# Row buffers for the last two batches, pads cleared ahead of the last rows, a tile table with tiles on partitions, and four PSUM banks for the first maxima

## The chip, the cores and the metric

One core of a Trainium2 chip runs the whole program in one launch. The metric is device time in microseconds (us), the median of several runs; the lower the better. Beside the runs there is one execution that was taken with the hardware profiler, and all rows below are of that execution.

## The reference, cut to what matters

32 batches of 100 tokens with 256 features attend to a context of 1444 tokens each, with 16 heads of 16 features. Then every token goes to 3 of 12 experts (256 to 640 to 256).

```python
x = x + tanh(g_xattn[0]) * xattn(layernorm(x), ctx_2048, Wq, bq, Wk, bk, Wv, bv, Wo, bo)
x = x + tanh(g_ffn[0]) * ffn(layernorm(x), Wr, br, w1, b1, w2, b2, Wp1, bp1, Wp2, bp2)

# ffn
probs = softmax(x @ Wr + br)
top_vals, top_idx = top_k(probs, 3)
ew = softmax(top_vals)
for e in range(12):
    sel = top_idx == e
    mask, cnt = sel.any(-1), sel.sum()
    w_e = sum(where(sel, ew, 0)) / max(cnt, 1)
    h = relu(x @ w1[e] + b1[e]) @ w2[e] + b2[e]
    out = out + mask * (w_e * h)
phi = sigmoid(relu(mean(out, tokens) @ Wp1 + bp1) @ Wp2 + bp2)
out = out * (1 - 0.8 * (phi > 0.7))
```

## The kernel before

The program has two blocks, `attention` and `experts`; a block ends when all five engines have met at a barrier (the branch at L117).

*Attention* is a pipeline by hand. Every engine's program runs over slots `g` from -10 to 417; a batch has 12 slots (`NT`), one for each tile of 128 context tokens, and the `AT_...` constants say at which slot after its start a batch gets to a step. So the order of each engine's work is fixed by the text, and engines meet by semaphores only. In a slot TensorE (L948 on) makes four score products, four products for the row maxima (`maxes`, L983), the values of one tile (`values`, six products into the one bank `v_ps`), in every second slot the keys of four tiles (`keys_of`, six products of 512 columns into the one bank `k_ps`), the products with the probabilities, and "small jobs" which all share the bank `small_ps` and so run strictly one after the other (`SMALL_NO` counts them; a job waits until the one before has been read). For each batch first the maxima over all keys are taken (slots 6 to 17 of a batch), then the scores (slots 20 to 31) get their exponential on ScalarE.

The maxima go through two PSUM banks, `max_ps[m % 2]`: TensorE writes the m-th when VectorE has reduced the one two before it (L679). The two banks `score_ps` hold scores; the first are made in slot 20. VectorE also splits the keys into two parts (`k_hl`, L858, behind ScalarE's L603), from which SP and ScalarE send them to `k_stack`, and sets some buffers to zero in slots 5 and 7 (L662, L707 to L709).

After a batch's scores its post steps run, from slot `AT_POST` on: "ut" (transposes of the result), "at", "o" (the output product), x1, its statistics (POOL makes `rstd`), the normalized row `x_row` (L782), "xt" and "lg" (the router's logits), the three best experts, "px" (how many rows each expert has so far, from `counts`), and `row_of` (L900), the place of each token's row in its experts' regions of the DRAM tensor `xs` (`rows_by_expert`). Then POOL adds to `counts` (L525) and scatters the 100 rows of `x_row` three times by indirect DMAs (L527). There is one `x_row`, so L782 of a batch waits until the scatters of the batch before have landed.

*The passage* comes after the last batch: TensorE sums `counts` over the tokens (L1122), VectorE writes the row at which each expert's rows end into `table` (L920), SP and ScalarE read these and clear 128 rows behind each expert's rows (`clear_pads`, L303 to L313, six experts each), and VectorE makes the table of the 86 tiles (L915 to L945): for each tile its expert, its first row, and its column, for all tiles in each partition. SP waits for the clears at the end of its block (L435). Ahead of that SP has loaded all 12 experts' weights into `w_all`, the last two and `b2` after the last scores (L430 and above).

*Experts*: for each of the 86 tiles SP loads 128 rows (`x_t`, L1275, up to 5 ahead), TensorE transposes them and makes 20 products of 128 columns and 10 of 256, and POOL adds the result into DRAM at the tokens' rows.

## Time and profile before

| what | value |
|---|---|
| median of 3 runs | 2182.04 us (2180.07 to 2186.03) |
| profiled execution, its own time | 2192.74 us |
| its span, first to last instruction | 2190.7 us |
| mean granted TensorE clock | 0.982 |
| TensorE busy (products) | 2086.5 us, 95% |
| TensorE busy (weight loads) | 1848.2 us, 84% |
| VectorE busy | 1477.6 us, 67% |
| ScalarE busy | 1308.7 us, 60% |
| POOL busy | 802.0 us, 37% |
| experts' first row load issued | 1752.11 us |

The span is shorter than the execution's own time by what lies around the first and last instruction. A busy time of 95% is an average over stages; the rows below are of the two stretches in which TensorE is not full. A row of the timeline gives the start and the duration, the engine, the line of the program, the operation with its output and inputs, and in brackets how long the engine was idle before it and what released it.

### The profile page before, as it was taken

What the parts mean: (1) busy time and instruction counts of PE and PEld (TensorE: products, weight loads), DVE (VectorE), ACT (ScalarE), POOL (GpSimd) and SP (SyncE); (2) the same over time, 40 slices, a digit from 0 to 9 for tenths busy, and PEclk for the clock granted to TensorE, in tenths of its full rate; (3) what the DMA queues carried; (4) which work ended last, traced back from release to release, by engine and by line L of the source; (5) the groups of instructions that cost most, each with busy time, mean ns of one, the idle gap of its engine ahead of it and who ended that gap; (6) DMA issues with size and microseconds to landing.
All of it is one profiled execution on the core that took longest, in us unless ns stands there. A gap on an engine that the chain in (4) does not pass through costs nothing. (4 is left out here: it accounts for less than half of the span.)

```text
span 2190.7 us, 63880 instructions
## 1 busy us (share of the span) xinstructions
PE 2086.5 (95%) x24150; PEld 1848.2 (84%) x24150; DVE 1477.6 (67%) x3325; ACT 1308.7 (60%) x3073; POOL 802.0 (37%) x1187
## 2 busy tenths in 40 slices
PE   6999999999999999999999999999998499999995
PEld 4788888888888888888888888888887389999994
DVE  5877777777777777777777777777775433333333
ACT  2466666666666656656666565666665377777771
POOL 4333343333444333343333343433331223433331
PEclk9999999999999999999999999999999799999997
DMA  5555455555555555555555555555546634333334
GB/s 156 150 130 151 131 141 138 143 136 138 133 134 141 140 141 135 138 133 134 136 144 132 144 142 132 138 136 143 138 127 224 242 66 120 59 59 61 60 55 134
DMA packets 226734, 286.87 MB, mean 131 GB/s; under 512 B 83416, under 2 KB 152892, under 8 KB 226172
## 3 DMA queue, kind: packets, MB, share of 16 engines
q1 hardware_dynamic: 200940, 253.17, 43.0%
q0 software_dynamic: 18528, 21.64, 5.7%
q10 hardware_dynamic: 6960, 7.99, 1.2%
q8 instruction: 191, 3.13, 0.6%
q14 instruction: 115, 0.94, 0.1%
HBM read 100.74 MB, written 39.64 MB: 64 GB/s over the span
## 5 line engine op out<-in xcount | busy, mean ns | idle before, releaser
L679 DVE TENSOR_REDUCE max_part<-max_ps 100x1 f32<-100x512 f32 (+1 forms) x1536 | 992.1, 655 | 357.9 <-PE max_ps L983 327.7
L547 ACT ACTIVATE probs<-score_ps 128x400 f32<-128x400 f32 x1498 | 734.3, 504 | 413.7 <-PE score_ps L966 405.4
L983 PE MATMUL max_ps<-k_stack,q_stack 96*100 96x512 f32 (+1 forms) x1536 | 598.6, 390 | 19.5 <-DVE max_part L679 18.4
L966 PE MATMUL score_ps<-q_stack,k_stack 97*128 97x200 f32 (+1 forms) x2996 | 598.6, 282 | 3.4 <-ACT probs L547 1.8
L966 PEld LDWEIGHTS score_ps<-q_stack,k_stack 97*128 97x128 f32 (+1 forms) x2996 | 463.1, 183 | 69.4 <-issue 30.4
L476 POOL TENSOR_TENSOR ctx_hi<-ctx_raw,zero_col 128x256 fp32r<-128x256 f32 (+1 forms) x384 | 213.7, 588 | 622.9 <-PE v_ps L997 610.4
L1036 PE MATMUL pv_ps<-probs,v_ones 128*17 128x100 f32 x12288 | 303.3, 250 | 5.8 <-ACT pv_out L562 3.2
L1036 PEld LDWEIGHTS pv_ps<-probs,v_ones 128*17 128x17 f32 x12288 | 256.4, 98 | 51.8 <-issue 34.6
L983 PEld LDWEIGHTS max_ps<-k_stack,q_stack 96*100 96x100 f32 x1536 | 257.4, 168 | 33.3 <-DVE max_part L679 28.8
L481 POOL TENSOR_TENSOR ctx_lo<-ctx_raw,ctx_hi 128x256 fp32r<-128x256 f32 (+1 forms) x384 | 260.1, 710 | 7.5
L603 ACT ACTIVATE k_hl<-k_ps,bk_c 128x512 fp32r<-128x512 f32 (+1 forms) x192 | 127.4, 664 | 211.2 <-PE k_ps L1014 193.8
L1259 POOL DMA_INDIRECT results_by_token<-y_t,slot x86 | 145.7, 1694 | 260.2 <-DMA results_by_token<-y_t,slot 240.3
L997 PE MATMUL v_ps<-w_hi,ctx_hi 128*128 128x256 f32 (+1 forms) x768 | 218.2, 284 | 3.5 <-ACT v_ones L614 3.5
L997 PE MATMUL v_ps<-w_lo,ctx_hi 128*128 128x256 f32 (+1 forms) x768 | 216.8, 282 | 0.0
L997 PE MATMUL v_ps<-w_hi,ctx_lo 128*128 128x256 f32 (+1 forms) x768 | 216.3, 282 | 0.0
L1444 PEld LDWEIGHTS h_ps<-xT,w_c 128*128 128x128 f32 x1720 | 207.1, 193 | 6.1 <-issue 1.7
L1444 PE MATMUL h_ps<-xT,w_c 128*128 128x128 f32 x1720 | 207.7, 276 | 1.1 <-ACT xT L1315 0.6
L1327 ACT ACTIVATE hid<-h_ps,w_c 128x128 f32<-128x128 f32 x430 | 157.7, 368 | 71.0 <-PE h_ps L1444 43.9
L1455 PE MATMUL y_ps<-w_c,hid 128*128 128x256 f32 x860 | 199.7, 379 | 0.0
L1395 DVE SCALAR_TENSOR_TENSOR y_t<-y_ps,wexp,b_w 128x256 f32<-128x256 f32 x86 | 41.6, 484 | 221.6 <-PE y_ps L1455 219.0
L1455 PEld LDWEIGHTS y_ps<-w_c,hid 128*128 128x128 f32 x860 | 156.8, 190 | 17.8
L614 ACT ACTIVATE v_ones<-v_ps 128x256 f32<-128x256 f32 (+1 forms) x384 | 146.9, 383 | 35.5 <-PE v_ps L997 22.0
(196 smaller groups left out, 2530.6 us busy)
## 6 DMA issues: line engine op xcount, KB each, us to landing
k_stack<-k_hl SPq DMA_DIRECT2D x496, 128.0 KB, 2.6
ctx_raw<-in_ctxT SPq DMA_DIRECT2D x64, 512.0 KB, 4.5
k_stack<-k_hl SPq DMA_DIRECT2D x496, 64.0 KB, 2.2
k_stack<-k_hl SPq DMA_DIRECT2D x252, 105.0 KB, 2.4
w_all<-in_w SPq DMA_DIRECT2D x24, 640.0 KB
ctx_raw<-in_ctxT SPq DMA_DIRECT2D x32, 420.0 KB, 4.6
k_stack<-k_hl SPq DMA_DIRECT2D x252, 52.5 KB, 2.0
x_t<-rows_by_expert SPq DMA_DIRECT2D x86, 134.5 KB
```

What stands on the lines that cost most here:

```text
L476: ins = pool.tensor_tensor(ctx_hi[:, c % 2, k, cols], ctx_raw[:, k, cols], zero[:].broadcast_to([128, CW[j] // 2]), ALU.add)
L481: ins = pool.tensor_tensor(ctx_lo[:, c % 2, k, cols], ctx_raw[:, k, cols], ctx_hi[:, c % 2, k, cols].bitcast(F32), ALU.subtract)
L547: act.activation(probs[0:tw, n % PROBS, :], score_bank(n)[0:tw, 0:UH * SQ], ACT.Exp, scale=SCALE).then_inc(exp_done, 1)
L614: act.activation(v_ones[b % 2][0:TW[i], i, :, 0:HD], v_ps[0:TW[i], 0:D].rearrange("p (h d) -> p h d", h=NH), ACT.Copy).then_inc(v_read, 1)
L679: dve.tensor_reduce(max_part[b % 2][:, h, j:j + 1], max_ps[m % 2][0:SQ, 0:CW[j]], AX.X, ALU.max).then_inc(max_read, 1)
L966: ins = pe.matmul(score_bank(n)[0:TW[i], 2 * SQ * p:2 * SQ * (p + 1)], k_stack[b % 2][:, 2 * u + p, 128 * i:128 * i + TW[i]], q_stack[b % ...
L983: pe.matmul(max_ps[m % 2][0:SQ, 0:CW[j]], q_stack[b % 3][0:96, h // 2, SQ * (h % 2):SQ * (h % 2) + SQ], k_stack[b % 2][0:96, h // 2, k0[j] ...
L997: ins = pe.matmul(v_ps[0:tw, 0:D], c[:, (NC * b + i // TPC) % 2, k, keys], w[:, 1, k, :], start=(k == 0 and p == 0), stop=(k == KD - 1 and ...
L1036: ins = pe.matmul(pv_ps[32 * h:32 * h + VW, u * SQ:u * SQ + SQ], v_ones[b % 2][:, i, UH * u + h, :], probs[:, n % PROBS, h * SQ:h * SQ + S ...
L1327: act.activation(hid[t % 2][:, c, :], h_ps[c][:, 0:RT], ACT.Relu, bias=w1_c[t % 2][:, KD * FF + c:KD * FF + c + 1]).then_inc(h_relu, 1)
L1444: ins = pe.matmul(h_ps[c][:, 0:RT], w1_c[t % 2][:, k * FF + 128 * c:k * FF + 128 * c + 128], xT[:, k, :], start=(k == 0), stop=(k == KD - 1))
L1455: ins = pe.matmul(y_ps[(t - 1) % 2][:, 0:D], hid[(t - 1) % 2][:, m, :], w2_c[(t - 1) % 2][:, m, :], start=(m == 0), stop=(m == FM - 1))
```

## The change

Five things are changed.

- The last two batches have row buffers of their own (`last_rows`, in the room of `ctx_raw`). VectorE's `x_row` of these batches waits no longer for the scatter of the batch before; the wait stands at `row_of` now, in all batches.
- A new small job "pads" after the last product with probabilities sums the counts of the batches up to the last but one. From it VectorE writes where each expert's rows of these batches end, SP (nine experts) and ScalarE (three) clear 256 rows from there (`REGION` grows by 128 rows), and POOL's scatters of the last batch wait until all clears have landed.
- The table is made with a tile in each partition: columns of one element for each of 86 tiles, three products with the identity that turn them into a row, and one copy into `table`.
- The weights of experts 10 and 11 are loaded in the experts block, behind the first four row loads; tiles 10 and 11 wait for them.
- The first 56 maxima (`EARLY`) go through four banks, `max_ps` and `score_ps`; the first two scores wait until all of these have been read. Three groups of memsets go from slots 5 and 7 to slots 1 and 3.

```diff
+EARLY = UH * (AT_SCORE - AT_MAX)
+PAD_SLOT = NT * (B - 1) + AT_PV + 11
...
         def clear_pads(eng, some):
-            eng.wait_ge(pad_ready, 1)
+            eng.wait_ge(small_read, SMALL_NO["pads", 0] + 1)
+            eng.wait_ge(tail_consts, N_TAIL)
...
-                eng.dma_start(xs[bass.ds(row, RT), :].rearrange("(r p) d -> p r d", p=128),
-                              zero_rows.unsqueeze(1).broadcast_to([128, RT // 128, XW])).then_inc(cleared, 16)
+                eng.dma_start(xs[bass.ds(row, 2 * RT), :].rearrange("(r p) d -> p r d", p=128),
+                              zero_rows.unsqueeze(1).broadcast_to([128, 2, XW])).then_inc(cleared, 16)
+        def max_bank(m):
+            return (max_ps + score_ps)[m % 4] if m < EARLY else max_ps[m % 2]
+        def row_buf(b):
+            return x_row[:] if b < B - 2 else last_rows[b - (B - 2)]
...
-                    load_experts(range(10, NE))
                     sp.dma_start(b2_w[:, 0:NE, :], b2.partition_broadcast(128)).then_inc(experts_in, 16)
-            clear_pads(sp, range(0, NE, 2))
+                if g == PAD_SLOT:
+                    clear_pads(sp, range(0, 9))
...
                     pool.tensor_tensor(counts[:], counts[:], chosen[:], ALU.add).then_inc(counted, 1)
+                    if b == B - 1:
+                        pool.wait_ge(cleared, 16 * NE)
...
+                    if b == B - 1:
+                        clear_pads(act, range(9, NE))
...
+                if g == CONST_SLOT - 2:
+                    set_stack(1)
                 if g == CONST_SLOT + 2:
-                    set_stack(1)
                     set_ones(1)
-                if g == CONST_SLOT + 4:
+                if g == CONST_SLOT:
                     set_stack(2)
...
+                    if b == B - 1:
+                        dve.wait_ge(small_done, SMALL_NO["pads", 0] + 1)
+                        dve.tensor_tensor(table[0:1, 3 * TILES:], small_ps[0:1, 0:NE], base[0:1, :],
+                                          ALU.add).then_inc(small_read, 1)
...
-                    wait(dve, scattered, 16 * TOPK * b)
-                    dve.tensor_scalar(xn, x1[:], mv2[:, 0:1], rstd2[:, 0:1], ALU.subtract,
+                    if b < B - 2:
+                        wait(dve, scattered, 16 * TOPK * b)
+                    else:
+                        dve.wait_ge(tail_consts, N_TAIL)
+                    dve.tensor_scalar(row_buf(b)[:, 0:D], x1[:], mv2[:, 0:1], rstd2[:, 0:1], ALU.subtract,
...
+                    wait(dve, scattered, 16 * TOPK * b)
                     dve.tensor_copy(row_of[:], route[:]).then_inc(row_ready, 1)
...
+            dve.tensor_scalar(past[:, 0, :], ends, tile_no, None, ALU.is_le).then_inc(tail_own, 1)
+            step(dve.scalar_tensor_tensor(past[:, 1, :], ends, tile_no, ntiles, ALU.is_le, ALU.mult), 2)
+            step(dve.tensor_reduce(t_past, past, AX.X, ALU.add))
...
+            dve.wait_ge(table_done, 1)
+            step(dve.tensor_copy(table[0:1, 0:3 * TILES].rearrange("p (i t) -> p i t", i=3),
+                                 small_ps[0:1, 0:3 * 128].rearrange("p (i t) -> p i t", i=3)[:, :, 0:TILES]))
...
+                if n < 2:
+                    pe.wait_ge(max_read, EARLY)
...
-                wait(pe, max_read, m + 1 - 2)
+                wait(pe, max_read, m + 1 - (4 if m < EARLY else 2))
...
+                if kind == "pads":
+                    pe.wait_ge(counted, B)
+                    ins = pe.matmul(bank[0:SQ, 0:NE], ones[:], counts[:, 0:NE], start=True, stop=True)
...
+            pe.wait_ge(table_ready, 1)
+            for i in range(3):
+                ins = pe.matmul(small_ps[0:1, 128 * i:128 * i + 128], t_cols[:, i:i + 1], ident[:], start=True, stop=True)
+            ins.then_inc(table_done, 1)
...
+            for e in range(FIRST_EXPERTS, NE):
+                sp.dma_start(w_all[:, e, 0:KD * FF].rearrange("p (k f) -> p k f", k=KD), w1[e]).then_inc(late_in[e], 16)
+                sp.dma_start(w_all[:, e, KD * FF:WX], b1[e]).then_inc(late_in[e], 16)
+                sp.dma_start(w_all[:, e, WX:WW].rearrange("p (m d) -> p m d", m=FM), w2[e]).then_inc(late_in[e], 16)
...
+                if FIRST_EXPERTS <= t < NE:
+                    act.wait_ge(late_in[t], 16 * 3)
```

How this moves the instructions is seen at three places. The first is VectorE in slots 3 to 7, before (`k_hl` is the split of the keys, `max_part` a maximum):

```order
L858 SCALAR_TENSOR_TENSOR k_hl<-k_ps,bk_c,k_hl 128x512
...
L662 MEMSET q_stack 97x1600
L665 MEMSET v_ones 128x192
L667 MEMSET v_ones 128x272
L668 MEMSET v_ones 36x16
L858 SCALAR_TENSOR_TENSOR k_hl<-k_ps,bk_c,k_hl 128x512
L679 TENSOR_REDUCE max_part<-max_ps 100x1 x4
L883 TENSOR_SCALAR x_in<-x_in,mv,rstd 100x256
L662 MEMSET q_stack 97x1600
L707 MEMSET pv_ps 128x512
L708 MEMSET x_row 100x269
L709 MEMSET small 100x16
L679 TENSOR_REDUCE max_part<-max_ps 100x1 x4
```

and the same place of the changed kernel:

```order
L676 MEMSET q_stack 97x1600
L722 MEMSET pv_ps 128x512
L723 MEMSET x_row 100x269
L724 MEMSET small 100x16
L882 SCALAR_TENSOR_TENSOR k_hl<-k_ps,bk_c,k_hl 128x512
...
L679 MEMSET v_ones 128x192
L681 MEMSET v_ones 128x272
L682 MEMSET v_ones 36x16
L882 SCALAR_TENSOR_TENSOR k_hl<-k_ps,bk_c,k_hl 128x512
L693 TENSOR_REDUCE max_part<-max_ps 100x1 x2
L693 TENSOR_REDUCE max_part<-score_ps 100x1 x2
L907 TENSOR_SCALAR x_in<-x_in,mv,rstd 100x256
```

The memsets that stood between the first four maxima and the next four stand ahead of the split of the keys in slot 3, and of each four maxima two come out of the score banks.

The second place is VectorE in the last batch's post steps, before, with the semaphores that a row waits for:

```order
L717 RECIPROCAL inv_sum<-small_ps 100x16 [waits x1_stored,small_done]
...
L782 TENSOR_SCALAR x_row<-x,mv,rstd 100x256 [waits scattered,mv2_ready,rstd2_ready]
L732 TENSOR_TENSOR logits<-small_ps,br_b 100x12 [waits small_done]
...
L900 CAST row_of<-route 100x3 [waits dve_own]
L915 CAST ctx_raw<-ctx_raw 128x86 [waits pv_done,tail_consts]
```

and of the changed kernel (its buffer for the last rows lies in `ctx_raw`):

```order
L732 TENSOR_TENSOR table<-small_ps,base 1x12 [waits small_done]
L737 RECIPROCAL inv_sum<-small_ps 100x16 [waits x1_stored,small_done]
...
L806 TENSOR_SCALAR ctx_raw<-x,mv,rstd 100x256 [waits tail_consts,mv2_ready,rstd2_ready]
L752 TENSOR_TENSOR logits<-small_ps,br_b 100x12 [waits small_done]
...
L925 CAST row_of<-route 100x3 [waits scattered,dve_own]
L937 CAST ctx_raw<-ctx_raw 128x1 [waits pv_done,tail_consts]
```

The read of the pads' sums stands first, and the wait for `scattered` has gone from the normalized row to `row_of`.

The third place is SP from its load of `b2` to its first row load, before (the load of `table` into a register and the clear stand six times):

```order
L339 DMA w_all<-in_w 128x1280
L430 DMA b_w<-in_b 128x3072
L410 DMA after_attention<-x 100x256 [waits small_read]
L311 TENSOR_LOAD table [waits pad_ready]
...
L313 DMA rows_by_expert<-ctx_raw 128x269
...
L117 UNCONDITIONAL_BRANCH [waits res_cleared,experts_in,cleared,x1_stored]
...
L1275 DMA x_t<-rows_by_expert 128x269
```

and of the changed kernel (nine times):

```order
L439 DMA b_w<-in_b 128x3072 [waits max_done,score_done]
L313 TENSOR_LOAD table [waits tail_consts,small_read]
...
L315 DMA rows_by_expert<-ctx_raw 128x2x269
...
L420 DMA after_attention<-x 100x256 [waits small_read]
L119 UNCONDITIONAL_BRANCH [waits experts_in,res_cleared,x1_stored]
...
L1304 DMA x_t<-rows_by_expert 128x269
L1309 DMA w_all<-in_w 128x1280
```

The clears now stand ahead of the store of the last x1, SP's branch no longer waits for them, and the weights follow the first row loads.

## Rows read from the trace of the kernel before

**Rows 1.** Windows by stage: us, busy time of each engine, granted TensorE clock, DMA share, GB/s
```profile
core 0: us, PE busy (x) PEld busy (x) DVE busy (x) ACT busy (x) POOL busy (x), PEclk, DMA share, GB/s
...
45.00:50.00 5.00, 5.00 (x22) 4.66 (x23) 2.94 (x5) 0.96 (x3) 2.73 (x4) 0.60 0.57 131
...
60.00:80.00 20.00, 16.83 (x84) 12.54 (x84) 17.22 (x32) 4.35 (x11) 8.21 (x15) 1.00 0.68 183
...
200.00:1600.00 1400.00, 1387.95 (x17915) 1219.24 (x17914) 1088.15 (x2448) 852.33 (x2071) 548.19 (x891) 1.00 0.53 137
...
1700.00:1720.00 20.00, 16.18 (x330) 13.06 (x328) 5.97 (x28) 13.97 (x36) 2.38 (x4) 1.00 0.87 329
...
1800.00:2150.00 350.00, 350.00 (x2431) 330.39 (x2431) 123.82 (x302) 256.22 (x531) 128.75 (x77) 1.00 0.37 68
```

**Rows 2.** Waits from 25 to 85 us: us in total, times, longest us
```profile
DVE max_part L679 <- PE max_ps L983: 6.2, 9, 1.4
```

**Rows 3.** Window of VectorE alone, from its first to its 56th maximum
```profile
34.86:84.12 49.26, 41.96 (x75) 0.93 0.60 161
```

**Rows 4.** Timeline of VectorE at the start: start us, duration us
```profile
24.57 0.42 DVE L874 BATCH_NORM_STATS2 stats<-x_in 100x6 f32<-100x256 f32 x1
29.08 0.75 DVE L858 SCALAR_TENSOR_TENSOR k_hl<-k_ps,bk_c,k_hl 128x512 fp32r<-128x512 f32 x1 [4.09 <-ACT k_hl L603]
...
38.30 1.39 DVE L662 MEMSET q_stack<- 97x1600 f32 x1 [0.28 <-issue]
...
40.79 2.77 DVE L679 TENSOR_REDUCE max_part<-max_ps 100x1 f32<-100x512 f32 x4
```

**Rows 5.** Timeline of TensorE at the start
```profile
41.53 0.48 PE L983 MATMUL max_ps<-k_stack,q_stack 96*100 96x512 f32 x1 [2.44 <-DVE max_part L679]
...
83.33 0.45 PE L966 MATMUL score_ps<-q_stack,k_stack 97*128 97x200 f32 x2
```

**Rows 6.** Timeline of VectorE in the passage
```profile
1729.96 0.41 DVE L782 TENSOR_SCALAR x_row<-x,mv,rstd 100x256 f32<-100x256 f32 x1 [7.10 <-DMA rows_by_expert<-x_row,row_of]
...
1738.06 0.17 DVE L900 CAST row_of<-route 100x3 uint32<-100x3 f32 x1
...
1739.34 0.18 DVE L918 COPY probs<-small_ps 128x24 f32<-128x24 f32 x1 [0.77 <-PE small_ps L1122]
...
1739.77 0.17 DVE L920 CAST table<-probs 100x12 int32<-100x12 f32 x1
...
1741.46 1.23 DVE L928 TENSOR_TENSOR probs<-probs,ctx_raw 128x1032 f32<-128x1032 f32 x1
...
1749.17 0.17 DVE L945 TENSOR_TENSOR wexp<-probs 128x12 f32<-128x12 f32 x1
```

**Rows 7.** Timeline of SP's queue in the passage
```profile
1740.96 6.60 SPq L313 DMA_DIRECT2D rows_by_expert<-ctx_raw  x6
1752.11 16.21 SPq L1275 DMA_DIRECT2D x_t<-rows_by_expert  x9
```

**Rows 8.** Waits of SP's queue from 1690 to 1790 us
```profile
SPq L435 <- DMA rows_by_expert<-ctx_raw: 3.3, 1, 3.3
```

**Rows 9.** Timeline of POOL in the passage
```profile
1718.22 0.24 POOL L525 TENSOR_TENSOR counts<-counts,chosen 100x24 f32<-100x24 f32 x1
...
1721.31 0.99 POOL L527 DMA_INDIRECT rows_by_expert<-x_row,row_of  x1 [0.31 <-issue]
...
1723.22 0.57 POOL L491 TENSOR_TENSOR rstd<-rstd,half 100x1 f32<-100x1 f32 x1
1738.31 0.23 POOL L525 TENSOR_TENSOR counts<-counts,chosen 100x24 f32<-100x24 f32 x1 [14.52 <-DVE row_of L900]
...
1743.86 0.99 POOL L527 DMA_INDIRECT rows_by_expert<-x_row,row_of  x1 [0.30 <-issue]
```

**Rows 10.** Timeline of TensorE in the passage
```profile
1718.31 0.61 PE L1071 MATMUL small_ps<-ident,pv_out 128*100 128x128 f32 x4 [0.72 <-ACT pv_out L562]
...
1738.64 0.59 PE L1122 MATMUL small_ps<-counts,ctx_raw 100*128 100x24 f32 x2 [1.92 <-issue]
```

**Rows 11.** DMA issues of the whole span: engine, count, KB each, us to landing
```profile
results_by_token<-ctx_raw ACTq DMA_DIRECT2D x1, 3200.0 KB, 22.1
```

More of the change, by code:

```diff
@@ L163, in attention @@
         zero_rows, ones_wide = tail[:, 0:XW], tail[0:SQ, 272:400]
[L164 to L165 removed]
+        tile_no_i, tile_no = tail[:, 400:401].bitcast(I32), tail[:, 401:402]
+        last_rows = [tail[0:SQ, 404 + XW * i:404 + XW * (i + 1)] for i in range(2)]
         q_stack[1] = sb("q_stack1", [97, NP, 2 * SQ], F32R)
@@ L174, in attention @@
         room = probs[:].rearrange("p n q -> p (n q)")
[L175 to L179 removed]
+        totals, tmp, share, ntiles, ends = (room[:, 32 * i:32 * i + n] for i, n in enumerate((2 * NE, NE, NE, NE, NE)))
+        past = room[:, 160:160 + 2 * NE].rearrange("p (i e) -> p i e", i=2)
+        t_past = room[:, 192:194]
+        t_valid, t_offset = room[:, 194:195], room[:, 195:196]
+        t_cols = room[:, 196:199]
         x_in = sb("x_in", [SQ, D])
@@ L1180, in experts @@
         x_in = [sem(f"x_in{p}") for p in range(AHEAD)]
+        late_in = {e: sem(f"late_in{e}") for e in range(FIRST_EXPERTS, NE)}
         w1_ready = sem("w1_ready")
```

83 lines of the change are left out of this document (31 added, 52 removed).

## The prediction

> **What bounds the kernel now.** I read the windows by stage first. From 200 to 1600 us TensorE works 1387.95 of 1400 us, and from 1800 to 2150 us it works all 350 us, in both at the full granted clock of 2.4 GHz [rows 1]. The change leaves the instructions of these two stages as they are, so it can only pay at the start, and in the passage from attention to experts.
>
> *The start.* From 60 to 80 us VectorE is busy 17.22 us of 20 and TensorE 16.83 [rows 1]; neither is full. The waits tell why: over 25 to 85 us VectorE's maxima wait 6.2 us, in 9 pieces, for TensorE's products [rows 2], though TensorE has time to spare: with two banks it can't run ahead, so whenever it turns to a key projection VectorE has only two products in stock. VectorE alone, from its first maximum at 34.86 to its 56th at 84.12, is busy 41.96 of 49.26 us [rows 3]. In that stretch lie the four memsets at 38.30, of which the next maximum comes at 40.79 [rows 4]; meanwhile TensorE stands still for 2.44 us at 41.53 [rows 5], and from 45 to 50 us its granted clock averages 0.60 [rows 1], mostly the lower of its two levels, 1.2 GHz in place of 2.4. The first score product starts at 83.33 [rows 5].
>
> *The passage.* VectorE's timeline shows x_row of the last batch at 1729.96 after a wait of 7.10 us for the scatter of the batch before [rows 6], then row_of at 1738.06, then the table until 1749.34. The clears of the pads are issued from 1740.96 to 1747.56 [rows 7], and SP waits for them another 3.3 us [rows 8], to 1750.9. That is what ends the block: SP issues the first row load of the experts at 1752.11 [rows 7].
>
> **The change, part by part.**
>
> *Start.* The memsets of slot 7 go to slots 1 and 3. In slot 3 VectorE is idle from 24.99 (24.57 and 0.42) to 29.08, waiting 4.09 us for ScalarE [rows 4], so 2.5 us of memsets fit; were that cover gone, they would cost what they cost now. Out of the stretch go 2.49 us of them and 0.28 us before the first (its row's idle). With four banks TensorE can hold four products ready, against a key projection that now starves VectorE by at most 1.4 us at a time [rows 2]; so I let the 6.2 us of waits go. Together 9.0 us. Two things come back: the first two scores now wait until all 56 early maxima are read, where 83.33 lay 0.79 us before 84.12; and a few hand-offs stay, for the row-maximum product still waits for VectorE's last maximum of the batch; I allow 0.7 us. Forecast **-7.5 us** for the first score, and for all of TensorE's full stage after it. Ends: -2.8 (memsets alone) and -9.0. I take the value near the top because TensorE has the time: what VectorE must do in the stretch is 39.5 us, and TensorE needs less at full clock even now.
>
> *Passage, the chain of the last batch.* The new "pads" product waits for the counts of batch 30, which POOL adds from 1718.22 to 1718.46 [rows 9]. By its like, the totals product (counts end at 1738.54, product at 1738.64 [rows 10], VectorE reads at 1739.34 for 0.18 [rows 6]), the pads' rows are in the table 0.98 us later, at 1719.44. The transposes "ut" share the bank and wait for that read; they ran at 1718.31 [rows 10], so the chain starts **1.2 us later**. But x_row no longer waits for the scatter: rstd is ready at 1723.79 [rows 9], plus 1.2 and 0.06, 1725.05 in place of 1729.96. So row_of comes 4.9 us earlier, at 1733.15; it takes over the wait for the scatter of batch 30, which landed by 1729.9. POOL's counts end 0.49 us after row_of's start, as now [rows 6, 9]: 1733.64.
>
> *Passage, the clears.* From the table's write (1739.94) to SP's first issue it is 1.02 us, and six issues take 6.60 us, 1.25 apart [rows 6, 7]. Now nine stand on SP: 1719.44 + 1.02 + 8 x 1.25 = 1730.46 for the last. Its landing took 3.7 us from the issue (1747.2 to 1750.9): 1734.2. ScalarE's three take 3.8 us behind its copy for the product o; its next copy waits for that product, x1, the statistics, x_row and a transposition, which is longer, so I cost them at nothing; without that cover they would cost their 3.8 us. The x1 store that SP is moved past is waited for only at the end of the block, and lands before it. The Trainium skill (DMA: Bandwidth & Descriptors, "Anatomy of one DMA") puts the fixed cost at about 2 us, mostly the receipt of the last write; by that the clears would land at about 1733.1, and the sum would be 0.6 us better. The row is longer, and I keep it.
>
> *Passage, POOL's end.* New is that the last three scatters wait for all clears, 1734.3. From the end of the counts to the end of the third scatter it was 3.84 us in batch 30 (1718.46 to 1722.30) and 6.30 us in batch 31 (1738.54 to 1744.85) [rows 9]; in the second VectorE ran the table's 1.23-us instructions beside it [rows 6], which are gone now. I take 4.4, near the quiet one. The Trainium skill (SBUF — State Buffer, "Who interferes with whom") says that tensor_tensor takes only the read side of the port pair that VectorE shares with GpSimd, and infers that writing descriptors is not held up by it; by that the 6.30 would stay, and the sum would be 1.9 us worse. Then the landing: no row has it for this scatter; ends are 2 and 3.7 us (the clears), I take 2.6. So POOL ends at 1741.3 in place of 1750.9: **-9.7 us** with rounding. VectorE's table is no rival for the end: from 1734.5 it is 12 instructions, which at the 0.2 us of its small ones [rows 6] make 2.5, then three small products and one copy: done by 1738.5. Ends for the passage: -1.3 (below) and -11.5 (clears in time, landing 2).
>
> *Experts.* Experts 10 and 11 are needed at tiles 10 and 11, and a tile takes 4.6 us (2431 of TensorE's instructions in 350 us, 32 a tile [rows 1]); that covers their loads. The 2.6 MB stand on SP's queue ahead of the row load of tile 4, needed 18.4 us or more after the first. The stage moves 68 GB/s at a share of 0.37 [rows 1], so 184 GB/s when full: 14.2 us. I cost it at nothing.
>
> **Sum.** -7.5 - 9.7 = -17.2 us on the profiled execution's 2192.74 us (span 2190.7), so 2175.5. The median of the runs shown, 2182.04, lies 10.7 us lower; taking the same 17.2 from it gives **2164.8 us**.
>
> **The rivals.**
> 1. *More banks don't help*: TensorE is held in order by the single v_ps and k_ps banks or by ScalarE's copies, and VectorE goes on starving. For it: ScalarE also issues key copies here. Against: its waits in the rows are on TensorE. Then -2.8 - 9.7 = -12.5: 2169.5. Chance 0.12.
> 2. *The clears land late*, for all bytes share the engines: 3228 KB of clears beside b2's 1536 KB and a scatter. The clear of the results, 3200 KB, took 22.1 us to land [rows 11]. At that, from the first issue at 1720.46, the clears land at 1742.6 and POOL ends at 1749.6: -1.3 - 7.5 = -8.8, 2173.2. Against: twelve smaller clears on two queues landed within 10 us of the first issue [rows 7, 8]. Chance 0.11.
> 3. *The stall comes back at row_of*: the scatter of batch 30 landed 7.6 us after its last issue, beside 4.1 MB of loads; beside 4.9 MB of clears and b2, at twice that, it lands at 1737.5, 4.3 us after row_of is due, of which 0.7 were lost to the clears anyway: -13.6, 2168.4. Chance 0.06.
> 4. *Slower*: the late weights starve the row loads. If the queue serves the 2.6 MB at the 68 GB/s that the stage moves now, tile 4's rows come some 43 us after the first load, not 18.4, and TensorE stands 24 us: +7, 2189. It decides from a stop of 23.7 us, 17.2 and the bound of 6.5 below. Against: ahead of the passage, from 1700 to 1720 us, where such loads are under way, the engines move 329 GB/s [rows 1]. Chance 0.03.
>
> **How the numbers follow.** My forecast has 0.68. Its own ends are 2161.5 (both stages at their good ends, -20.5) and 2169 (each stage some 2 us short). The range, 2160.5 to 2174.0, takes in rivals 1 to 3 at their prices, and a microsecond at the good end for the spread of runs. What a measurement can tell from no change is 0.3%, 6.5 us: faster means below 2175.5. The forecast, rivals 1 and 3 and most of 2 are faster: 0.92; the rest of 2, with a start that also falls short, is the same: 0.05; rival 4 is slower: 0.03.
>
> **What would show it.** In the profile after: the first score product at about 75.8 us, VectorE's waits for max_ps in the first 85 us under 1.5 us, and no granted clock of 0.60 at 45 to 50 us; counted from the same point of the last batch (its last "ut" now), x_row without a wait for the scatter; SP's last clear landing about when row_of is written; DMA_INDIRECT of the last batch behind the clears and not behind row_of; the first row load of the experts at about 1752.1 - 17.2 = 1734.9; no wait of TensorE at tile 4. A first score later than 80 us, a wait of row_of on the scatter, or SP waiting past POOL at the block's end would make it wrong.

## The result, and the profile after

The changed kernel takes 2178.78 us (median of 22 runs, 2171.03 to 2184.8) against 2186.17 us of the kernel before (22 runs, 2180.07 to 2190.84): ratio 0.997, 95% interval 0.9961 to 0.9979. By the ratio that is 6.6 us less (the medians differ by 7.4), where 17.2 us less were forecast, and the time lies outside the forecast range. The median of the 22 runs of the kernel before also lies 4.1 us above that of the three shown ahead of the prediction. Of the kernel with the start alone (below), one disturbed execution of 5237.3 us is left out of the ratio.

The profiled execution after the change takes 2176.29 us (span 2174.6). Since one execution of each kernel proved too little, the kernel before and the changed one were each profiled three times. By stage, in us (first score product; from there to the start of the last PV product; from there to the first row load of the experts; to the last y_t; to the load of the results; to the end):

| | first score | middle | passage | experts | end | rest |
|---|---|---|---|---|---|---|
| before, shown | 83.33 | 1633.4 | 35.40 | 402.7 | 6.95 | 28.9 |
| before, 2nd and 3rd | 81.78, 82.67 | 1634.7, 1628.3 | 33.75, 33.73 | 402.5, 403.4 | 7.17, 6.92 | 28.7, 28.7 |
| after, shown | 78.77 | 1625.9 | 29.03 | 402.5 | 9.84 | 28.6 |
| after, 2nd and 3rd | 82.07, 82.14 | 1626.5, 1628.2 | 30.43, 30.42 | 402.9, 403.3 | 10.24, 10.09 | 28.6, 28.7 |
| mean difference | -1.6 | -5.3 | -4.3 | 0.0 | +3.0 | -0.1 |

They sum to -8.3 (with rounding), between profiles whose own spans differ by 2187.6 - 2179.4 = 8.2. So the start has a fifth of its announced gain and the passage somewhat under a half, the end has lost 3 us that the prediction did not have, and the middle differs too, though the change leaves its instructions alone.

**The start.** The waits of the changed kernel from 25 to 85 us (engine, line, what for: us in all, times, longest):

```profile
POOL ctx_hi L485 <- DMA ctx_raw<-in_ctxT: 27.2, 4, 8.7
...
ACT k_hl L618 <- DMA k_stack<-k_hl: 12.1, 3, 5.2
...
DVE max_part L693 <- PE score_ps L1003: 2.2, 1, 2.2
...
DVE max_part L693 <- PE max_ps L1003: 1.0, 2, 0.7
```

VectorE's wait for TensorE's maxima has fallen from 6.2 us in 9 pieces [rows 2] to 3.2 in 3, where the prediction had it under 1.5. And 6.2 was high: the five other profiles with two banks show 4.4 to 4.8 us, mean of the six 4.9; the twelve with four banks (below) show 2.0 to 5.8, mean 3.5. What is late next is new: ScalarE's k_hl copy waits for the key stacks of the chunk before, POOL for context. The timeline of the changed kernel shows why (start, duration, engine, line, operation):

```profile
51.10 2.51 SPq L387 DMA_DIRECT2D queries<-q_hl  x4
56.30 0.58 SPq L398 DMA_DIRECT2D q_stack<-queries  x1
...
58.82 0.59 SPq L302 DMA_DIRECT2D k_stack<-k_hl  x1
...
61.38 1.62 SPq L343 DMA_DIRECT2D ctx_raw<-in_ctxT  x1
...
64.64 0.69 ACT L618 ACTIVATE k_hl<-k_ps,bk_c 128x512 fp32r<-128x512 f32 x1 [5.21 <-DMA k_stack<-k_hl]
...
78.77 0.45 PE L986 MATMUL score_ps<-q_stack,k_stack 97*128 97x200 f32 x2 [1.22 <-DVE max_part L693]
```

SP issues batch 1's queries, stands 2.7 us until they have landed, issues four transfers into q_stack, and only then, at 58.82, the key stacks that ScalarE needs. ScalarE stands for 5.21 us, behind it VectorE and TensorE. The windows of the changed kernel give the cost (length, busy time of PE, PEld, DVE, ACT and POOL, granted clock, DMA share, GB/s):

```profile
45.00:50.00 5.00, 3.79 (x20) 2.46 (x19) 4.29 (x9) 1.85 (x5) 2.27 (x4) 1.00 0.46 113
60.00:65.00 5.00, 2.76 (x16) 2.10 (x14) 3.25 (x7) 0.36 (x1) 0.00 (x0) 1.00 0.85 199
65.00:70.00 5.00, 4.25 (x18) 3.55 (x19) 3.92 (x8) 0.99 (x3) 3.03 (x6) 0.77 0.82 236
1712.00:1722.00 10.00, 2.84 (x12) 1.77 (x10) 5.38 (x25) 1.13 (x5) 0.76 (x2) 0.50 1.10 268
1724.00:1726.00 2.00, 0.05 (x1) 0.00 (x0) 1.60 (x11) 0.00 (x0) 0.00 (x0) 0.50 0.05 16
```

The low clock of 45 to 50 us [rows 1] is gone; a stop at 60 to 65 has come, and the clock falls behind it to a mean of 0.77.

**The passage.** The changed kernel's timeline, the answer to [rows 6, 7, 9]:

```profile
1709.47 10.91 SPq L315 DMA_DIRECT2D rows_by_expert<-ctx_raw  x9
...
1714.79 0.41 DVE L806 TENSOR_SCALAR ctx_raw<-x,mv,rstd 100x256 f32<-100x256 f32 x1 [0.96 <-POOL rstd L500]
...
1722.88 0.17 DVE L925 CAST row_of<-route 100x3 uint32<-100x3 f32 x1
...
1723.12 0.23 POOL L535 TENSOR_TENSOR counts<-counts,chosen 100x24 f32<-100x24 f32 x1 [8.37 <-DVE row_of L925]
1726.51 1.05 POOL L540 DMA_INDIRECT rows_by_expert<-ctx_raw,row_of  x1 [3.15 <-issue]
...
1729.16 0.99 POOL L540 DMA_INDIRECT rows_by_expert<-ctx_raw,row_of  x1 [0.30 <-issue]
1732.75 0.20 POOL L1261 MEMSET ident<- 128x128 f32 x1 [2.59 <-POOLq L119]
...
1733.66 0.41 SPq L1304 DMA_DIRECT2D x_t<-rows_by_expert  x1
```

x_row no longer waits for the scatter. But after the counts POOL stands 3.15 us: the windows above show the DMA engines full until 1722 and idle from 1724 (share 0.05), and the last clear, issued at 1720.01, landed at 1724.86. Where the clears are in time this gap is 1.38 us (a row further down); 1.8 us are the clears'. The three scatters then take 1726.51 to 1730.15, 3.64 us, and POOL's first instruction of the next block comes 2.59 us after them. What the passage has gained lies behind row_of: from there to the first row load it is 10.8 to 11.4 us in the three profiles, 14.1 to 15.0 in the three of the kernel before.

**The end.** The late weights never stop TensorE (the experts take 402.5 us, as before). But from the last y_t, at 2136.12, to the load of the results at 2145.96 it is 9.84 us in place of 6.95.

### The profile page after: what moved, and what is told of

Its sections match the earlier page's. It is cut to its first block and busy times, and to the rows that moved or that the text cites. A ratio compares the mean times of both kernels' runs of the same rounds, so it can differ in the third digit from the quotient of the medians.

```text
span 2174.6 us, 63929 instructions
## 1 busy us (share of the span) xinstructions
PE 2084.3 (96%) x24158; PEld 1847.2 (85%) x24158; DVE 1464.7 (67%) x3319; ACT 1308.7 (60%) x3073; POOL 806.2 (37%) x1188
## 3 DMA queue, kind: packets, MB, share of 16 engines
q8 instruction: 192, 3.15, 0.6%
## 5 line engine op out<-in xcount | busy, mean ns | idle before, releaser
L693 DVE TENSOR_REDUCE max_part<-max_ps 100x1 f32<-100x512 f32 x1508 | 974.8, 655 | 349.0 <-PE max_ps L1003 319.5
L1003 PE MATMUL max_ps<-k_stack,q_stack 96*100 96x512 f32 x1508 | 585.1, 388 | 8.3 <-DVE max_part L693 6.8
L1003 PEld LDWEIGHTS max_ps<-k_stack,q_stack 96*100 96x100 f32 x1508 | 252.3, 167 | 16.3 <-DVE max_part L693 11.9
L1288 POOL DMA_INDIRECT results_by_token<-y_t,slot x86 | 151.8, 1766 | 256.8 <-DMA results_by_token<-y_t,slot 240.5
L1017 PEld LDWEIGHTS v_ps<-w_lo,ctx_hi 128*128 128x128 f32 (+1 forms) x768 | 141.5, 184 | 28.1
```

The source lines that it names most:

```text
L693: dve.tensor_reduce(max_part[b % 2][:, h, j:j + 1], max_bank(m)[0:SQ, 0:CW[j]], AX.X, ALU.max).then_inc(max_read, 1)
L1003: pe.matmul(max_bank(m)[0:SQ, 0:CW[j]], q_stack[b % 3][0:96, h // 2, SQ * (h % 2):SQ * (h % 2) + SQ], k_stack[b % 2][0:96, h // 2, k0[j]:k ...
L1017: ins = pe.matmul(v_ps[0:tw, 0:D], c[:, (NC * b + i // TPC) % 2, k, keys], w[:, 1, k, :], start=(k == 0 and p == 0), stop=(k == KD - 1 and ...
L1288: pool.indirect_dma_start(out=ys, out_offset=bass.IndirectOffsetOnAxis(ap=slot[t % SLOTBUFS][:], axis=0), in_=y_t[t % OUT][:], in_offset=None,
```

## The experiments

### The two parts alone, and repeated executions

The start alone is the kernel before with these lines (and `max_bank` in the places of `max_ps[m % 2]`); the rest alone is the changed kernel without them:

```diff
+                if g == CONST_SLOT - 2:
+                    set_stack(1)
-                if g == CONST_SLOT + 4:
+                if g == CONST_SLOT:
                     set_stack(2)
+                if n < 2:
+                    pe.wait_ge(max_read, EARLY)
-                wait(pe, max_read, m + 1 - 2)
+                wait(pe, max_read, m + 1 - (4 if m < EARLY else 2))
```

> A second profile of the kernel before, to see how far its stages move from one execution to the next. Theory: the middle (first score product to the start of the last PV product) differs from the 1633.4 us of the first profile by several us, while the start (first score product at 83.3 us) and the passage (last PV start to first row load, 35.4 us) repeat within 1 us. Rival: the middle repeats within 1 us; then the change did shorten it by 7.5 us.

> A second profile of the changed kernel. Theory: first score product at 78.8 us, passage 29.0 us, both within 1 us; the end (last y_t to the load of the results), 9.8 us, comes out between 7 and 11 us if it is chance, at 9.8 again if the late weights cause it; the middle moves by several us against 1625.9. Rival: the middle repeats.

> The kernel before with the start alone (four banks for the first 56 maxima, memsets in slots 1 and 3). If the gains of start and passage add, this gives about -4.6 us and a first score product at 78.8 us. Rival: nothing of the start's gain arrives at the end (the middle takes it back): 0 us with the first score product still at 78.8 us.

> The changed kernel without the start's part (two banks, memsets in slot 7 again). First score product at 83.3 us as before, passage 29.0 us. If the parts add: -2 to -4 us (the passage's -6.4 less up to 2.9 given back at the end). Rival: the passage's gain is given back whole: 0 us.

> A third profile of the kernel before. If the middle depends on the kernel: 1632 to 1635 us again. If it is chance from execution to execution: it may come out below 1632. Start: first score product between 81.5 and 83.5 us. x_row's wait for the scatter of batch 30 anywhere from 0 to 7.1 us, with the passage 33.7 to 35.4 us.

> A third profile of the changed kernel. If the middle depends on the kernel: 1625 to 1632 us. First score product 78.5 to 82.5 us, passage 29 to 31 us, end 9.5 to 11 us, and again about 6 us below the kernel before.

> A second profile of the start alone. If the middle is chance: it may fall to 1626 to 1631 us here too; if it needs both parts: 1632 us or more. First score product 79 to 82.5 us; time 2 to 5 us below the kernel before.

> A second profile of the change without the start. If the middle is chance: it may fall to 1626 to 1631 us; if it needs both parts: 1632 us or more. First score product 81.5 to 83.5 us, passage 29.5 to 31 us, end 9.5 to 11 us; time 0 to 3 us below the kernel before.

Measured: the changed kernel 0.9974 (0.9959 to 0.9989) and 0.9968 (0.9955 to 0.9981); the start alone 0.9977 (0.9963 to 0.9992) and 0.9971 (0.9958 to 0.9983), 4 to 6 us; the rest alone 0.9992 (0.9974 to 1.001) and 0.999 (0.9977 to 1.0004), no difference that can be told. Within this noise the parts add. The rest gains 4 us in the passage (29.87 and 30.28 us) and gives 3 to 4 back at the end (10.91 and 10.72).

The start's first score product came at 82.47 and 84.34, so the 78.77 of the first profile was a good execution. Over all twelve profiles with four banks and the q_stack transfers in their old place (the experiments below included) it lies between 77.3 and 84.3, mean 80.5; over the six with two banks between 81.8 and 84.3, mean 82.9: 2.3 us.

The middle moves from execution to execution: after four profiles without both parts at 1632 to 1635 us, the third of the kernel before gave 1628.3, the second of the start alone 1625.7. The theory that it needs both parts fell. Chance alone is not shown either: the six profiles with two banks have a mean of 1632.1 us, the twelve with four 1628.5, with a spread (standard deviation) of 2.5 us in each group, so the difference of 3.6 is about three of its standard errors. It grows in small steps: the four-bank profiles are ahead by 2.9 us at row_of of the first batch, by 4.0 at the 12th, by 5.9 at the 31st. No single instruction accounts for it.

And one step of the prediction fell with the second profile of the kernel before. Its timeline:

```profile
1727.21 0.41 DVE L782 TENSOR_SCALAR x_row<-x,mv,rstd 100x256 f32<-100x256 f32 x1 [0.96 <-POOL rstd L491]
```

No wait for the scatter, where the profile shown had 7.10 us [rows 6]. There POOL began to scatter batch 30 1.96 us after the start of the last PV product, for it had waited for the load of x of the next batch, and ScalarE's copy of the result came 0.95 us after that start; in the second profile these are 0.16 and 2.99, so the scatter had 4 us more. In all other profiles but one ScalarE's copy starts 1.97 to 3.41 us after. The third profile has no wait either. From the last PV product to row_of it is 21.35 us in the profile shown, and 18.2 to 19.2 in the six others of kernels with one row buffer, against 17.7 to 19.1 in the five of the changed kernel and of the rest alone.

### What holds the start now

```diff
                 b = batch_at(g, AT_XQ + 4)
+                if g in (NT + AT_XQ + 4, NT + AT_XQ + 5):
+                    b = 1 if g == NT + AT_XQ + 5 else None
                 if b is not None:
                     wait(sp, q_written, 16 * 4 * (b + 1))
```

> The changed kernel, with batch 1's four transfers into q_stack one slot later on SP, behind the key stacks of that slot (the start's own bound, if the theory holds: SP stands about 2.7 us for the queries' landing, then issues four transfers, while the key stacks that ScalarE's next k_hl copy needs are due). Theory: ScalarE's wait for k_stack at 59 to 68 us (5.2, 7.0 and 6.6 us in three profiles with four banks) falls below 2 us, TensorE keeps 2.4 GHz there, and the first score product comes 3 to 5 us earlier than the mean of those three (81.1): 76 to 78 us; the time is 3 to 5 us below the changed kernel's. Rival: the transfers themselves are the bound (DMA share 0.8 to 1.0): the wait moves to the next key stacks or the context load, and the first score product stays at 79 to 82 us.

Measured, timeline of this kernel:

```profile
52.03 2.52 SPq L387 DMA_DIRECT2D queries<-q_hl  x4
54.59 0.60 SPq L302 DMA_DIRECT2D k_stack<-k_hl  x1
...
57.22 0.58 SPq L400 DMA_DIRECT2D q_stack<-queries  x1
...
62.29 0.69 ACT L620 ACTIVATE k_hl<-k_ps,bk_c 128x512 fp32r<-128x512 f32 x1 [2.44 <-PE k_ps L1036]
...
69.07 0.69 ACT L620 ACTIVATE k_hl<-k_ps,bk_c 128x512 fp32r<-128x512 f32 x1 [3.98 <-DMA k_stack<-k_hl]
...
77.07 0.45 PE L988 MATMUL score_ps<-q_stack,k_stack 97*128 97x200 f32 x2 [0.71 <-DVE max_part L695]
```

The key stacks go out at 54.59 in place of 58.82, the copy that waited 5.21 us for them waits for TensorE instead, and the first score product comes at 77.07, 3.5 us before the mean of the twelve. The lowest of the twelve is 77.27, so one profile shows little; but the second with this order (*Together*, below) has 76.14, and so both lie below all twelve. A smaller wait for key stacks, 3.98 us, follows at 69.07, as the rival said, where the theory had under 2. The time (0.9976, 0.9959 to 0.9994) can't be told from the changed kernel's here; the passage of this execution was 31.82.

### What holds the passage now

Half of each clear (it leaves out the zeros of the second 128 rows), and the same bytes in longer pieces, for which the tail of ctx_raw is laid out anew with one own row buffer:

```diff
-  xs[bass.ds(row, 2 * RT), :].rearrange("(r p) d -> p r d", p=128), zero_rows.unsqueeze(1).broadcast_to([128, 2, XW])
+  xs[bass.ds(row, RT), :].rearrange("(r p) d -> p r d", p=128), zero_rows.unsqueeze(1).broadcast_to([128, 1, XW])
```

```diff
-  zero_rows = tail[:, 0:XW]
+  zero_rows = tail[:, 0:2 * XW]
-  xs[bass.ds(row, 2 * RT), :].rearrange("(r p) d -> p r d", p=128), zero_rows.unsqueeze(1).broadcast_to([128, 2, XW])
+  xs[bass.ds(row, 2 * RT), :].rearrange("(p r) d -> p (r d)", r=2), zero_rows
```

> The changed kernel with each clear cut to its first 128 rows: it leaves out the zeros of the second 128 rows. If the bytes of the clears gate POOL's last scatters (DMA share near 1 from 1712 to 1722 us): the clears land about 4 us earlier, the scatters start within 0.5 us of the counts (3.2 and 4.3 us in the profiles of the changed kernel), and the passage takes 26 to 27 us in place of 29.0 to 30.4. Rival: the twelve issues and the landing gate it, at whatever size: passage as before the cut, within 0.7 us.

> The changed kernel with each clear written as 128 pieces of 2152 bytes in place of 256 of 1076 (a partition holds two rows of zeros), and one own row buffer in place of two (the last batch uses x_row, whose last scatter landed long before). Same bytes. Theory: the engines spend their time per piece (200 to 250 GB/s with 1076-byte rows, 390 to 430 GB/s with the weights' 5-KB rows), so the clears land some 4 us earlier and the last scatters start within 0.5 us of the counts, as with half the bytes: passage 27 to 28 us in place of 29.0 to 31.8. Rival: the bytes or the DRAM side count, and the passage stays at 29 to 32 us.

Measured: passage 27.72 and 27.59 us, the second with a time of 0.9958 (0.9945 to 0.997); in both the first scatter starts 1.86 us after row_of, as it does in the kernel before. POOL in the kernel with the longer pieces, and one window of it and of the changed kernel's second profile:

```profile
1727.39 0.23 POOL L535 TENSOR_TENSOR counts<-counts,chosen 100x24 f32<-100x24 f32 x1 [8.37 <-DVE row_of L925]
1729.00 1.05 POOL L540 DMA_INDIRECT rows_by_expert<-x_row,row_of  x1 [1.38 <-issue]
```

```profile
1716.00:1722.00 6.00, 2.30 (x9) 1.15 (x7) 1.84 (x6) 0.45 (x2) 0.76 (x2) 0.50 0.98 346
```

```profile
1716.00:1722.00 6.00, 2.78 (x10) 1.49 (x8) 1.55 (x5) 0.34 (x1) 0.76 (x2) 0.50 1.05 235
```

So the clears did gate the last scatters, for 2.3 us of the passage. Not their bytes as such: with the engines full in both (0.98 and 1.05), pieces of 2152 bytes moved at 346 GB/s, pieces of 1076 at 235. The Trainium skill (DMA: Bandwidth & Descriptors, "Why small descriptors are slow") names a fixed cost of about 3 cycles for each packet and 32 bytes for each DMA operation; that goes the way of the trace, but an estimate from it for this pair is some 5%, and the windows show 47%.

The length of the pieces alone is not the cause either. In the changed kernel's first profile the same short pieces move at 337 GB/s for the first 2 us with full engines, and at 258 in the 6 us behind them, the engines as full:

```profile
1712.00:1714.00 2.00, 0.62 (x2) 0.00 (x0) 1.09 (x3) 0.00 (x0) 0.09 (x1) 0.50 1.05 337
1714.00:1720.00 6.00, 1.41 (x6) 1.03 (x6) 2.52 (x10) 0.74 (x3) 0.67 (x2) 0.50 1.11 258
```

The edit for longer pieces also changes where a partition writes: two neighbouring rows in place of two that lie 128 rows apart. That, and what makes the rate fall after the first 2 us, was not tried by itself.

A tempting remedy made it worse: the clears earlier, by counts that are one batch older, and so larger.

```diff
-REGION = B * SQ + 2 * RT
+REGION = B * SQ + 3 * RT
-PAD_SLOT = NT * (B - 1) + AT_PV + 11
+PAD_SLOT = NT * (B - 2) + AT_POST + 6
-                    if b == B - 1:
+                    if b == B - 2:
                         pool.wait_ge(cleared, 16 * NE)
```

> The changed kernel with the pads' job six slots earlier, from the counts through batch 29, so that each clear takes 384 rows in place of 256; all twelve on SP; the scatter of batch 30 waits for them, the last one no more. Theory: the clears gate the last scatters now, so the passage falls from 29.0 to 30.4 us to 25 to 26.5 us, with the scatters within 0.5 us of the counts, though 1.6 MB more are written. Rival: the added bytes push b2's load and the scatter of batch 30 back, and row_of of batch 31 waits for that scatter: passage 28 us or more.

Measured: 1.0049 (1.0035 to 1.0062), passage 44.13 us. The timeline:

```profile
1732.56 1.04 POOL L540 DMA_INDIRECT rows_by_expert<-ctx_raw,row_of  x1 [22.04 <-DMA rows_by_expert<-ctx_raw]
...
1737.09 0.42 DVE L804 TENSOR_SCALAR ctx_raw<-x,mv,rstd 100x256 f32<-100x256 f32 x1 [20.89 <-POOL rstd L500]
```

The clears are issued from 1701.64 on and the last lands at 1732; POOL waits for them in order, and behind that wait stands rstd of the last batch. The windows of this profile show what took so long (columns as above):

```profile
1700.00:1707.00 7.00, 6.23 (x127) 5.22 (x126) 3.40 (x17) 5.41 (x15) 0.00 (x0) 1.00 1.04 400
1707.00:1715.00 8.00, 5.16 (x88) 3.37 (x86) 2.06 (x10) 3.61 (x10) 0.92 (x2) 1.00 1.11 280
1715.00:1723.00 8.00, 0.00 (x1) 0.00 (x0) 1.09 (x3) 0.00 (x0) 0.00 (x0) 0.54 1.13 235
1723.00:1732.00 9.00, 0.00 (x0) 0.00 (x0) 0.00 (x0) 0.00 (x0) 0.00 (x0) 0.50 1.11 236
```

To 1707 the engines still move the last of the 9.2 MB of weights that stand ahead on SP's queue; from then on it is mostly the clears' own 5.0 MB, at 235 to 280 GB/s, which take some 20 us. The rival had batch 30's scatter late, but neither the way in which that reaches the last batch (POOL's order) nor the size.

```diff
-            return x_row[:] if b < B - 2 else last_rows[b - (B - 2)]
+            return x_row[:]
-                    if b < B - 2:
-                        wait(dve, scattered, 16 * TOPK * b)
-                    else:
-                        dve.wait_ge(tail_consts, N_TAIL)
+                    wait(dve, scattered, 16 * TOPK * b)
```

> The changed kernel without the own row buffers: x_row for all batches, with its wait for the scatter of the batch before. By the prediction's step, x_row waits again and the passage grows by 4.9 us. Theory now: the scatter of batch 30 has mostly landed by then (no wait in the second profile of the kernel before, 1.5 us in the third kernel with that wait), so 0 to 1.5 us.

Measured: 0.9969 (0.9957 to 0.9981), as the changed kernel; passage 29.95 us, and x_row waits 0.96 us for POOL's rstd, not for the scatter. The own row buffers give nothing here.

### What the end lost

```diff
+            for e in range(FIRST_EXPERTS, NE):
+                sp.dma_start(w_all[:, e, 0:KD * FF].rearrange("p (k f) -> p k f", k=KD), w1[e]).then_inc(late_in[e], 16)
+                ...
             sp.wait_ge(x1_stored, 16 * B)
```

> The changed kernel with experts 10 and 11 loaded on SP in the attention block, behind the clears and the x1 store, and waited for only at tiles 10 and 11 as in the change. Theory: the late weights, beside the first row loads and y scatters, put POOL's y scatters behind, and that lag stays to the end (9.8 to 10.9 us from the last y_t to the load of the results, 7.0 without the change); loaded here, most of it lands while the engines idle, so the end takes 7 to 8 us and the kernel gains about 3 us. Rival: the end stays at 10 us, as something else of the change makes it (the lag of the scatters would be chance or the row buffers' order).

Measured: 0.9991 (0.9974 to 1.0007); the end 10.94 us, so the rival held, and the passage 33.74: the loads share the engines with the clears, and the last scatters start 6.9 us after row_of. Where the change puts the late weights is better. Following POOL's y scatters tile by tile shows the real cause. In the changed kernel:

```profile
1789.21 0.43 SPq L1321 DMA_DIRECT2D x_all<-after_attention  x1
...
1789.71 1.82 POOL L1288 DMA_INDIRECT results_by_token<-y_t,slot  x1 [2.78 <-DMA results_by_token<-y_t,slot]
1801.59 1.56 POOL L1288 DMA_INDIRECT results_by_token<-y_t,slot  x1 [10.06 <-DMA results_by_token<-y_t,slot]
...
1829.93 0.48 DVE L1432 SCALAR_TENSOR_TENSOR y_t<-y_ps,wexp,b_w 128x256 f32<-128x256 f32 x1 [2.64 <-PE y_ps L1492]
1830.71 0.83 DVE L1413 COPY w_c<-w_all 128x1280 f32 x1 [0.30 <-issue]
...
1830.87 2.09 POOL L1288 DMA_INDIRECT results_by_token<-y_t,slot  x1 [2.52 <-DMA results_by_token<-y_t,slot]
1835.56 2.01 POOL L1288 DMA_INDIRECT results_by_token<-y_t,slot  x1 [2.60 <-DMA results_by_token<-y_t,slot]
```

At tile 10 SP loads x1, 3200 KB in one transfer; POOL waits 10.06 us for the landing of the scatter beside it, and the next starts 8.06 us after the end of its y_t (this is called the lag). Each scatter waits for the landing of the one before. A scatter of 1.55 us with its landing of 2.5 is shorter than a tile of 4.61, so the lag falls by 0.55 us a tile. At a lag of 5.0 to 5.2, though, the scatter starts while VectorE copies the next w2: it takes 2.0 to 2.1 us, 1830.87 to 1835.56 is 4.69, longer than a tile, and the lag stays. In the kernel before, at the same lag:

```profile
1848.63 0.48 DVE L1395 SCALAR_TENSOR_TENSOR y_t<-y_ps,wexp,b_w 128x256 f32<-128x256 f32 x1 [2.64 <-PE y_ps L1455]
1849.76 0.83 DVE L1376 COPY w_c<-w_all 128x1280 f32 x1 [0.65 <-issue]
...
1849.53 1.55 POOL L1259 DMA_INDIRECT results_by_token<-y_t,slot  x1 [2.48 <-DMA results_by_token<-y_t,slot]
1853.57 1.56 POOL L1259 DMA_INDIRECT results_by_token<-y_t,slot  x1 [2.49 <-DMA results_by_token<-y_t,slot]
```

Here VectorE's copy started 0.35 us later, behind the scatter's start, which then took 1.55: the lag went on falling, to 0.74 by tile 30. The Trainium skill (SBUF — State Buffer, "Who interferes with whom") has it that a copy in one of VectorE's 2-port modes and GpSimd's descriptor writing want one port pair, and that the one that comes first blocks the other; the order of the rows agrees with that, except that the copy which came second still took its 0.83 us.

```diff
-                    sp.dma_start(x1[:], x1s.rearrange("b (q i) d -> (b q) i d", i=TPP)).then_inc(x1_in, 16)
+                if t >= NE and (t - NE) % 2 == 0 and (t - NE) // 2 < TPP:
+                    i = (t - NE) // 2
+                    sp.dma_start(x1[:, i, :], x1s.rearrange("b (q i) d -> (b q) i d", i=TPP)[:, i, :]).then_inc(x1_in, 16)
```

> The changed kernel with the experts' load of x1 (3200 KB in one transfer at tile 10) in 25 transfers of 128 KB, at every second tile from 10 to 58. Theory: that load puts POOL's y scatters 8 us behind at tile 10 in every kernel; they make up 0.55 us a tile until the scatter's descriptor writing meets VectorE's copy of w2 (lag of 5.0 to 5.2 us, 2.1 us in place of 1.55), where the changed kernel stays caught to the end. In pieces the lag stays under 3 us, and the end (last y_t to the load of the results) takes 7 us in place of 9.8 to 10.9: -3 us. Rival: the end stays near 10 us, for the lag has another cause.

Measured: 0.9963 (0.9947 to 0.9979); the lag is 1.98 us at tile 10 and under 2.7 from there to the end, and the end takes 7.11 us. So the load of x1 starts the lag. What in the rest of the change then keeps it caught:

```diff
-FIRST_EXPERTS = 10
+FIRST_EXPERTS = NE
+                    load_experts(range(10, NE))
                     sp.dma_start(b2_w[:, 0:NE, :], b2.partition_broadcast(128)).then_inc(experts_in, 16)
```

> The changed kernel with experts 10 and 11 loaded and awaited in attention, ahead of b2, as in the kernel before; the experts' programs are then those of the kernel before. If the late weights and their waits in the experts' programs keep the scatters caught: the end takes 7 us. If something upstream does (the larger regions of the rows, the tile table): 9.8 to 11 us again. The passage grows either way, for 2.6 MB more go ahead of the clears: 33 to 38 us.

> The kernel before with the late weights alone (experts 10 and 11 loaded behind the first four row loads, awaited at tiles 10 and 11). If the late weights and their waits keep the scatters caught: the end takes 9.8 to 11 us; if not: 7 us. First score product and middle as in the kernel before; passage 32 to 35 us.

Measured: the end takes 9.71 us with the weights as before, 6.84 with the late weights alone. (One execution each, so their times tell nothing.) So it is neither the late weights nor their waits, but something upstream. All twelve profiles with the rest and x1 in one piece end at 8.8 to 10.9, the six without the rest at 6.8 to 7.2, where in two of these the lag let go only at tile 34. Whether it is the larger regions, the table, or where VectorE's short stops fall (in the kernel before it starts the copy 0.65 us after y_t at tiles 10, 18, 26, 34 and 42) was not tried. The traces point to the stops: all six without the rest have them at these tiles, and in each the lag leaves its 5 us at tile 18 or 34; none of the twelve has a stop at either tile. What in the rest of the change moves the stops is not shown. The passages were 35.70 and 32.18: there the late weights do pay, 5.7 us against the mean of the changed kernel's three, and 1.5 to 3.2 in the kernel before.

### Together

The q_stack transfers one slot later, the longer pieces and x1 in 25 pieces, on the changed kernel:

> The changed kernel with batch 1's q_stack transfers one slot later, the clears in 2152-byte pieces and x1 in 25 pieces. If the three gains add: first score product at 76 to 78 us, passage 27 to 28 us, end 7 us, and 8 to 10 us below the changed kernel, 14 to 17 us below the kernel before (ratio 0.992 to 0.994). Rival: one of them gives nothing alone or together; the stage tells which.

Measured: 2175.75 us against 2189.46, ratio 0.9937 (0.9922 to 0.9952), 13.7 us below the kernel before, a little short of the 14 to 17 expected, and faster than the changed one (whose intervals above begin at 0.9955 or higher). The first score product is at 76.14, the passage 28.01, the end, by this timeline, 2145.07 - 2137.85 = 7.22:

```profile
2137.85 0.48 DVE L1436 SCALAR_TENSOR_TENSOR y_t<-y_ps,wexp,b_w 128x256 f32<-128x256 f32 x1 [1.66 <-PE y_ps L1496]
...
2145.07 1.93 SPq L1332 DMA_DIRECT2D w_all<-results_by_token  x4
```

## Why the prediction was wrong, step by step

- *Start, -7.5.* The direction held: the memsets hide, and the start alone is worth some 5 us of time. But the first score product came only 2.3 us earlier (twelve profiles against six; 1.6 in the three pairs). The step that failed is "With four banks ... so I let the 6.2 us of waits go": the waits fell by 1.4 us in the mean (4.9 to 3.5). The sum went straight to VectorE's own work and did not ask what is late next. It was SP's order: the wait for batch 1's queries ahead of the key stacks, for which ScalarE stands 3 to 7 us at a time between 55 and 70 us in all twelve profiles with four banks, and never there in the six with two; with the transfers moved behind the key stacks the longest is 4.0, and the first score product comes earlier than in any of the twelve. So SP's order is shown to be a part of it, and a wait for key stacks remains. Rival 1 (ScalarE's copies, -2.8 in place of -7.5) had nearly the right size with the wrong reason.
- *x_row without the scatter's wait, -4.9.* Wrong: this is the term of the passage that failed. The wait of 7.10 us belonged to one execution; two more profiles of the kernel before have none, the first of the start alone has 1.5, and the kernel with one row buffer loses nothing.
- *"ut" 1.2 us later.* Not seen in the sum: from the last PV product to row_of nothing was lost. Something that the traces don't name already holds ScalarE's copy for 1 to 2.5 us more there in all profiles but the one shown and that of the early clears.
- *The clears.* The issues came out as forecast (nine in 10.91 us). "Its landing took 3.7 us" was taken over from clears of half the size; the engines were full, the last clear took 4.9 to 6.5 us to land in the three profiles, and the last scatters started 3.6 to 4.3 us after row_of, in place of the 1.86 of a kernel whose clears are in time. This is rival 2 at less than its price; half the bytes and longer pieces both show it.
- *POOL's end.* The 4.4 us ran from the end of the counts to the end of the third scatter. Where the clears are in time that is 1.38 + 3.64 = 5.0, so 0.6 short; behind it come 2.59 us to POOL's next block, against 2.6 for the landing. That the scatters are shorter without the table's wide instructions held: the three take 3.64 us in place of 4.92. The other value named there, 6.30 as before, did not come. Beside VectorE's 1.23-us products the second scatter had taken 2.02 us in the kernel before, and now takes 0.99:

```profile
1741.54 2.02 POOL L527 DMA_INDIRECT rows_by_expert<-x_row,row_of  x1 [0.30 <-issue]
```

- *The passage as a whole*: -4.3 against -9.7.
- *Experts at nothing.* TensorE never stopped, as forecast, and rival 4 did not come; but +3.0 us came from POOL's scatters, an engine with 37% busy time whose chain is as long as a tile.
- *The median.* -17.2 was set against the median of three runs, which lay 4.1 us below that of 22.

The remainder, some 5 us of the middle between the three pairs of profiles, was in no term of the sum; without it the change would have gained still less. The middle takes 1628 to 1635 us in the six profiles with two banks, 1624 to 1632 in the twelve with four. How much of the 3.6 us between their means is the change's and how much is chance stays open.

## What to carry to other kernels

A wait that one profiled execution shows is a price only if a second execution shows it; profile the kernel before twice where a term of the sum is a single wait. When a bound is lifted, walk every in-order queue of the stage (SP's too) for the next due transfer that stands behind another's landing. A chain that is nearly as long as the loop's period holds any delay that it once gets: ask what disturbs it, and cut the large transfer into pieces.

## What the runs showed of the hardware that was not expected

- With all DMA engines full, writes of zeros from SBUF to DRAM moved 337 GB/s in pieces of 1076 bytes for the first 2 us and 235 to 258 behind them; in pieces of 2152, to neighbouring rows, 346.
- Beside one 3200-KB load POOL waited 10.06 us for the landing of a 128-row scatter; beside the first of 25 pieces of that load, at the same place, 4.53.
- An indirect scatter of 128 rows takes 1.55 us, 1.8 when it starts some 0.45 us into VectorE's 0.83-us copy, and 2.0 to 2.1 when it starts 0.16 us into it.
- Three indirect scatters of 100 rows take 3.64 us, and took 4.92 beside VectorE's 1.23-us products of two tensors.
- Two executions of one kernel differ by up to 6.4 us in a stage of 1630 us in which TensorE is full.
